# A recommender tower on one core: the quarters of layer 1, the repack's queues and the order of the last stretch are changed

**Trace summary.** The page is one execution under the profiler, slowest core; times in us unless marked ns, Lnnn a source line. Parts: engine busy times, 40 slices in busy tenths (PEclk is TensorE's granted clock), DMA queues, the critical chain, the costliest instruction groups (busy, mean ns, idle before and its releaser), DMA issues.

```text
span 379.8 us, 13264 instructions
## 1 busy us (share of the span) xinstructions
PE 336.9 (89%) x6116; PEld 302.7 (80%) x6116; DVE 188.5 (50%) x92; ACT 132.9 (35%) x223; POOL 249.3 (66%) x271
## 2 busy tenths in 40 slices
PE   0788869699999999999999999999999999955995
PEld 0778758699988998889988998889888988744774
DVE  3899984459833495239732593249722740000000
ACT  3556572234322443233323432244222533530211
POOL 4777777777777777777777777777777777600200
PEclk9999998989999999999999999999999999986999
DMA  8965614726542534235422533244312532231410
GB/s 198 236 172 146 178 56 155 222 76 209 155 123 71 194 87 117 66 119 154 123 59 64 202 98 100 71 164 110 108 52 59 200 84 58 78 132 24 154 25 0
DMA packets 31477, 44.59 MB, mean 117 GB/s; under 512 B 17796, under 2 KB 23300, under 8 KB 31423
## 3 DMA queue, kind: packets, MB, share of 16 engines
q1 hardware_dynamic: 22182, 26.32, 22.6%
q0 software_dynamic: 8448, 17.18, 17.0%
q10 hardware_dynamic: 792, 0.26, 0.4%
HBM read 33.24 MB, written 10.49 MB: 115 GB/s over the span
## 4 chain that ended last, share of the span: by engine, by line
PE 77%; DVE 12%; issue 3%; DMA 3%; SPq 3%; ACT 1%; ACTq 0%; DVEq 0%
PE look_ps L364 34%; PE mid_ps L402 13%; PE layer_ps L420 11%; DVE match L565 10%; PE layer_ps L429 7%; PE mid_ps L376 6%; PE layer_ps L417 4%; DVE table_low L573 2%; SPq L220 2%; DMA scratch<-grams 1%; DMA look_ids<-in_look_rows 1%; PE layer_ps L437 1%; DMA pairs<-scratch 1%; ACT turned L625 0%; ACT hidden L651 0%
## 5 line engine op out<-in xcount | busy, mean ns | idle before, releaser
L334 POOL DMA_INDIRECT rows<-in_table,index x256 | 242.2, 946 | 81.8 <-issue 76.8
L565 DVE TENSOR_TENSOR match<-look_ids,row_number_ps 125x2048 fp32r<-125x2048 int16 x78 | 177.0, 2285 | 117.6 <-PE look_ps L364 111.4
L364 PE MATMUL look_ps<-match,table_high 125*128 125x256 f32 x624 | 161.2, 296 | 19.8 <-DVE table_low L573 17.4
L364 PE MATMUL look_ps<-match,table_low 125*128 125x256 f32 x624 | 155.0, 286 | 3.0 <-issue 3.0
L364 PEld LDWEIGHTS look_ps<-match,table_high 125*128 125x128 f32 x624 | 121.1, 194 | 28.7 <-issue 18.8
L364 PEld LDWEIGHTS look_ps<-match,table_low 125*128 125x128 f32 x624 | 121.5, 195 | 0.0
L402 PEld LDWEIGHTS mid_ps<-turned 128*32 128x32 f32 x4096 | 46.1, 111 | 23.5 <-issue 19.1
L402 PE MATMUL mid_ps<-turned 128*32 128x27 f32 x4096 | 55.1, 197 | 9.1 <-issue 3.6
L614 ACT COPY turned<-look_ps 128x512 f32<-128x512 f32 (+1 forms) x40 | 31.9, 798 | 62.4 <-PE look_ps L364 62.3
L625 ACT COPY turned<-mid_ps 128x512 f32<-128x512 f32 x64 | 43.0, 672 | 21.9 <-PE mid_ps L376 21.4
L420 PE MATMUL layer_ps<-pairs,w_pairs_sb 117*128 117x256 f32 x192 | 47.9, 386 | 0.0
(11 more groups left out here) (26 smaller groups left out, 55.1 us busy)
## 6 DMA issues: line engine op xcount, KB each, us to landing
scratch<-grams SPq DMA_DIRECT2D x8, 864.0 KB, 3.8
look_ids<-in_look_rows SPq DMA_DIRECT2D x40, 128.0 KB, 3.9
rows<-in_table,index POOLq DMA_INDIRECT x256
scratch<-grams SPq DMA_DIRECT2D x8, 416.0 KB, 4.6
pairs<-scratch SPq DMA_DIRECT2D x88, 29.2 KB
grams<-in_table SPq DMA_DIRECT2D x4, 448.0 KB
pairs<-in_table SPq DMA_DIRECT2D x3, 448.0 KB
hidden<-in_table SPq DMA_DIRECT2D x3, 448.0 KB
```

Source lines behind the costliest of these rows:

```text
L334: pool.indirect_dma_start(out=rows[j % 2][:, at, :], out_offset=None, in_=tables[GATHERED[at]], in_offset=bass.IndirectOffsetOnAxis(ap=ind ...
L364: last = nc.tensor.matmul(look_ps[pair % 2][:, r % 2, :], part[0:table_rows, r, c, :], match[number % 2][0:table_rows, c, :], start=(c == ...
L565: nc.vector.tensor_tensor(match[number % 2][0:table_rows], look_ids[b][0:table_rows, r % 2].unsqueeze(1).broadcast_to(shape), row_number_p ...
```

**Starting point.**

| what | value |
|---|---|
| profiled execution | 381.68 us |
| its span, first to last instruction | 379.8 us |
| PE busy | 336.9 us (89%) |
| PEld (weight loads) busy | 302.7 us (80%) |
| POOL busy | 249.3 us (66%) |
| VectorE (DVE) busy | 188.5 us (50%) |
| ACT busy | 132.9 us (35%) |
| mean granted clock of TensorE | 0.976 |

**Reference program.**

```python
combined = jnp.concatenate([dense_features[:, None, :], sparse_features], axis=1)      # 27 x 128
interactions = jnp.einsum('bnd,bmd->bnm', combined, combined)                           # gram, 27 x 27
z = jnp.concatenate([dense_features, interactions[:, _TRIU_I, _TRIU_J]], axis=1)        # 128 + 351
h = jnp.concatenate([z, r_dense_features], axis=1)
h = jnp.maximum(h @ W_top1 + b_top1, 0.0)                                               # 512
h = jnp.maximum(h @ W_top2 + b_top2, 0.0)                                               # 256
y = h @ W_top3
```

**Modification.** In the last stretch the quarters of layer 1 of group 5 are put one by one between the gram steps of group 6; layer 2 of group 5 goes behind gram step 0 of group 7, and layer 3 behind the last turn of group 7. ACT's copies and relus follow. The reads of `pairs` of group 6 are issued as those of group 7 were: chunk 0 by SP, chunk 1 by ACT (two DMAs before `relu2` of group 5 and two behind the next copy), chunk 2 by POOL after its last gather. The counts that are waited for are changed to match. PE's list from the last turn of group 7 on keeps its order, but for layer 3 of group 5, which is new before gram step 2.

```diff
+        CHUNK_DMAS = QUADS * 16
+        PAIRS_DMAS = CHUNKS * CHUNK_DMAS
...
-        def load_pairs(eng, g, c, signal):
-            for s in range(QUADS):
+        def pairs_by(g):
+
+            return PAIRS_DMAS * min(g + 1, groups - 2) + CHUNK_DMAS * max(0, g - groups + 3)
+
+        def load_pairs(eng, g, c, signal, quads=range(QUADS)):
+            for s in quads:
...
             def repack(g):
                 sp.wait_ge(mid_out, gram_number(g, STEPS - 1) + 1)
 
-                after(sp, pairs_in, PAIRS_DMAS * g)
+                after(sp, pairs_in, pairs_by(g - 1))
+                if g + 1 == groups:
+                    sp.wait_ge(middle_chunk_in, CHUNK_DMAS)
+                    sp.wait_ge(last_chunk_in, CHUNK_DMAS)
...
-                for c in range(CHUNKS if g + 1 < groups else 1):
+                for c in range(CHUNKS if g + 2 < groups else 1):
                     load_pairs(sp, g, c, pairs_in)
...
-            pool.wait_ge(scratch_in, SCRATCH_DMAS * groups)
-            pool.wait_ge(layer1_done, 2 * (groups - 2))
-            load_pairs(pool, groups - 1, CHUNKS - 1, last_chunk_in)
+            for g in (groups - 2, groups - 1):
+                pool.wait_ge(scratch_in, SCRATCH_DMAS * (g + 1))
+                pool.wait_ge(layer1_done, 2 * (g - 1))
+                load_pairs(pool, g, CHUNKS - 1, last_chunk_in)
...
             def layer1(g, o):
-                if o == 0 and g + 1 < groups:
-                    pe.wait_ge(pairs_in, PAIRS_DMAS * (g + 1))
-                if o == 0 and g + 1 == groups:
-                    pe.wait_ge(pairs_in, PAIRS_DMAS * (g + 1) - 2 * QUADS * 16)
-                    pe.wait_ge(middle_chunk_in, QUADS * 16)
-                    pe.wait_ge(last_chunk_in, QUADS * 16)
+                if o == 0:
+                    pe.wait_ge(pairs_in, pairs_by(g))
+                if o == 0 and g + 2 >= groups:
+                    pe.wait_ge(middle_chunk_in, CHUNK_DMAS * (g + 3 - groups))
+                    pe.wait_ge(last_chunk_in, CHUNK_DMAS * (g + 3 - groups))
...
             layer1(g - 2, 0)
-            layer1(g - 2, 1)
             gram(g - 1, 1)
             turn(g, 1)
-            layer1(g - 2, 2)
-            layer1(g - 2, 3)
+            layer1(g - 2, 1)
             gram(g - 1, 2)
             turn(g, 2)
-            layer2(g - 2)
+            layer1(g - 2, 2)
             gram(g - 1, 3)
             turn(g, 3)
-            layer3(g - 2)
+            layer1(g - 2, 3)
             turn(g, 4)
             gram(g, 0)
+            layer2(g - 2)
             turn(g, 5)
             gram(g, 1)
             turn(g, 6)
             turn(g, 7)
+            layer3(g - 2)
             gram(g, 2)
             layer1(g - 1, 0)
             gram(g, 3)
...
+            def read_middle(g, quads):
+                act.wait_ge(scratch_in, SCRATCH_DMAS * (g + 1))
+                act.wait_ge(layer1_done, 2 * (g - 1))
+                load_pairs(act, g, 1, middle_chunk_in, quads)
...
             take_turned(g, 0)
-            relu1(g - 2, 0)
             take_gram(g - 1, 1)
             take_turned(g, 1)
-            relu1(g - 2, 1)
+            relu1(g - 2, 0)
             take_gram(g - 1, 2)
             take_turned(g, 2)
             put_dense(g)
-            relu2(g - 2)
             take_gram(g - 1, 3)
             take_turned(g, 3)
-            copy_y(g - 2)
+            relu1(g - 2, 1)
             take_turned(g, 4)
             take_gram(g, 0)
+            read_middle(g - 1, range(0, QUADS // 2))
+            relu2(g - 2)
             take_turned(g, 5)
+            read_middle(g - 1, range(QUADS // 2, QUADS))
             take_gram(g, 1)
             take_turned(g, 6)
             take_turned(g, 7)
+            copy_y(g - 2)
             take_gram(g, 2)
             take_gram(g, 3)
             relu1(g - 1, 0)
             relu1(g - 1, 1)
-            act.wait_ge(scratch_in, SCRATCH_DMAS * groups)
-            act.wait_ge(layer1_done, 2 * (groups - 2))
-            load_pairs(act, groups - 1, 1, middle_chunk_in)
+            read_middle(g, range(QUADS))
             relu2(g - 1)
```

More of the change, by code:

```diff
@@ L146, in build @@
         SCRATCH_DMAS = 2 * 16
-        PAIRS_DMAS = CHUNKS * QUADS * 16
+        CHUNK_DMAS = QUADS * 16
+        PAIRS_DMAS = CHUNKS * CHUNK_DMAS
         WEIGHT_DMAS = 5 * 16
```

**Effect.** Run time went down by 2.8%.

The changed kernel's median is 372.56 us (4 runs, 372.14 to 372.69), that of the kernel before beside it 383.64 us. The ratio is 0.9716, 95% interval [0.9675, 0.9756], and 11.1 us lie between the medians. The profiled execution took 372.14 us, span 370.3. The forecast was 374.5 within 371.4 to 379.0, and 372.6 for the profiled execution.

What follows compares the result with a forecast made beforehand. The bound was PE's chain, left once for group 6's scratch write and 12 reads. Gram step 3 of group 7 ending at 343.8 instead of 352.97 gains 9.1: 383.61 - 9.1 = 374.5 us, range 371.4 to 379.0.

Steps and rivals of the forecast that it cites:

- Gram step 3 of group 6 5.19 us earlier: One quarter (1.73) and layer 2 (3.46) leave PE's path ahead of this step, which ends at 325.16.
- The write, 4.96 within 4.5 to 5.5: SP's write of group 6's grams to scratch: 4.96 us as in group 5, landed at 330.7, between 330.3 and 331.2.
- ACT's reads hold gram step 2 by 1 us: Group 7: PE idle from 337.3 to 338.4 behind ACT, whose reads take 3.7 us among its copies.
- Gram steps at 1.74 to 1.80: Lengths taken for group 7's gram steps on PE: step 0 1.80 us, steps 2 and 3 1.74 each.
- The two gaps, taken at 0.2: PE's stops inside group 7's gram steps 0 and 1 (1.18 and 2.40 before), read as waiting for instructions, shrink to 0.2.
- the gaps' rival: Gaps inside group 7's gram steps come back in full: gain 4.8, 378.8 us; chance 0.12.
- The read's issue time: Group 6's 12 reads, 10.03 us of issue on SP, split over three queues: last issue 336.5, pairs usable 338.1.
- the rival of a transfer-bound read: Group 6's reads no shorter, 11.65 us after the landing: gain 5 to 7, 376.6 to 378.6 us; chance 0.04.
- Clock and tail: Granted clock 1.00 from 330 to the end; 26.8 us from group 7's gram step 3 to the span's end.
- the last rival: New idles drop the clock, which stays at 1.2 GHz through the tail: 11.6 slower, 395 us; chance 0.05.
- The footing: Sum made on the profiled execution, 381.68 to 372.6; it lies 1.93 under the median, which goes from 383.61 to 374.5.

Runs made afterwards that it cites:

- ACT freed: Changed kernel with ACT's four reads of group 6 given to POOL, which then issues eight: 372.33 us, ratio 0.9736.
- the two experiments: Changed kernel with group 7's gram steps 0 and 1 close: 377.22 us; with layer 2 waiting for relu1 piecewise and steps 2 and 3 adjacent: 372.8 us.
- the shifted stream: Changed kernel with layers 2 and 3 waiting for their inputs piece by piece, plus 32 one-column matmuls at the start of PE's list: 377.3 us, ratio 0.9863.
- Order alone: Changed kernel's order of PE and ACT, with SP issuing all 12 reads of group 6 again: 378.22 us, ratio 0.992 against the kernel before.
- third comparison: Changed kernel measured a third time, unaltered, against the kernel before: 374.55 us, ratio 0.9812.

**Why the prediction held, and where its steps missed.**

- **Gram step 3 of group 6 5.19 us earlier.** From the first gram step to SP's write behind step 3 it is 326.91 - 311.49 = 15.42 us, against 330.91 - 310.39 = 20.52 before: 5.1. Right.
- **The write, 4.96 within 4.5 to 5.5.** Mis-sized: 5.54, 5.35 and 6.19 in the three traces of the changed kernel, two of them beyond the bounds. Of the three writes that gave the bounds, the longest (5.48) had a packet of instructions start 0.05 us behind its issue; I took group 5's, whose nearest packet started 1.75 us ahead of it, for its gathers. Rows 7 count a packet by its start: two landed between 331 and 337, not one, started at 331.0 and 335.5, one ahead of each gap.
- **ACT's reads hold gram step 2 by 1 us.** This step missed for the profiled execution, in its size. The sum put ACT's copies and its queue's issues one behind the other, 336.5 - 330.7 = 5.8 us from the landing to the last issue; the lines of ACT show them beside each other, and it took 336.63 - 332.45 = 4.18. So the last issue ended before PE was through step 1 (337.0), and the 0.67 of idle is the round trip for three copies behind that long step. With ACT freed 0.51 was left. The mechanism exists: in the four traces of the new order with a write of 6.19 to 7.19 and the reads on ACT and not held back, PE idled 1.65 to 2.02 ahead of step 2. It depends on which comes last.
- **Gram steps at 1.74 to 1.80.** Mis-sized both ways: 2.44 for step 1 beside the reads, 1.29 and 1.34 for steps 2 and 3 after them. The rows I took stood beside traffic themselves; the trace before has a step of 1.29 too, at 351.68, after the reads. From the first gram step to the end of step 3 of group 7 it took 343.50 - 311.49 = 32.0 us, against 343.8 - 310.39 = 33.4 in the sum. Of these 1.4 us steps 2 and 3 are 0.85 and step 2's earlier start is 0.5 (27.5 us after the first gram step, against 28.0), although the write and step 1 took longer than summed.
- **The two gaps, taken at 0.2.** None in group 7's steps in the profiled execution, so the gaps' rival did not come about; that they are PE waiting for its instructions is now borne out by the two experiments and by the gap that moved with the shifted stream. Missed was a place: one quarter between gram steps is less than two, and step 2 of group 6 stopped for 0.25, 0, and 0.56 in the three traces.
- **The read's issue time.** Order alone left 9.96 us of issue and 4.22 of idle. The Trainium skill (DMA: Bandwidth & Descriptors, Issuing engines are not separate DMA queues) has several queues save only issue time; that was the part that mattered here: with three queues the last issue ended 4.18 us after the landing and quarter 0 found its pairs, so the rival of a transfer-bound read falls.
- **Clock and tail.** 1.00 and 26.80, as said; the slow clock of the last rival did not stay in any run, though in the last stretch of the third trace of the changed kernel it fell once.
- **The footing.** The sum was made on one execution, 372.6 against 372.14. That it came so near is partly luck: the stretch was 1.4 us shorter than the sum, and the first gram step came 1.1 us later than in the trace before. Adding 1.93 for the median moved it away from the 372.56 of these runs; with 374.55 in the third comparison, the medians of the one kernel differ by as much.

**What to carry to other kernels.**

When a chain leaves the busiest engine once, cut both ends of the detour: here starting it earlier gave 3.35 us and shortening it 5.2, each with a quarter of layer 1 at half the clock; with both, two of three traces kept the full clock. Count DMA issues as time on the path wherever a dozen stand between a write and its reader, and put some on another queue only where that queue is done before its own next work is due. Compare traces from a point that the edit leaves alone, here the first gram step of group 6, because the executions differed by up to 5 us ahead of it.

**What the runs showed of the hardware that I had not expected.**

- PE can outrun its own instruction stream: with 256 instructions in about 2 us it stopped for 1.98 us while the DMA engines carried nothing but a packet of instructions, and 64 pairs put ahead moved the place of a gap by 64 matmuls.
- A gram step of 128 small matmuls (128x27) took 1.29 us with no DMA beside it, 1.49 to 1.64 beside one or two queues of reads of pairs, up to 2.44 beside three, through stalls of up to 0.32 us between matmuls. Why is open; a step beside the write alone took 1.29 in two traces, one beside the write and gathers 2.17, and layer 2's 128x256 matmuls did not slow.
- A write of 1.31 MB to DRAM took 4.54 to 7.19 us: 4.54 to 4.61 in most traces with no gathers beside it, 5.34 with a packet of instructions at its start, 4.80 to 5.24 beside gathers, 6.69 to 7.19 beside gathers with a packet 1.1 us into it. How the packet delays the write, and how much of the last is its own, was not tested.
